# Constants built on the chip by GpSimd, a split first load queue and new orders of work in a fused transformer block on 8 cores

## The diff under test

GpSimd makes the identity, the masks, the distances and the token numbers itself, with affine_select and iota, and the 256 KB of block-diagonal 16 x 16 weights are loaded as 32 KB and spread by four GpSimd multiplies. The tensor of constants is gone; its small columns join the small weights, whose load, with that of tile 0, is issued by ScalarE; the other loads are put in a new order. The q part of the ternary weights is made by comparing with thresholds (two VectorE instructions), and ScalarE sums the magnitudes of the last 320 of the second half's 768 columns. Tile 0 gets its norm weights in the evacuation after the transpose, in `hi_h(0)` and `lo_h(0)`. Ten warm-up matmuls are dropped. The lists of stages of all four engines are reordered throughout; of these the diff below shows the start and one place near the end.

```diff
         def _(sp):
             for k in range(KH):
                 sp.dma_start(wqkv_f[:, k, :], wqkv[:, k, :]).then_inc((ld_wqkv0, ld_wqkv1)[k], 16)
-            sp.dma_start(xs[:, 0, :], x_t[:, 0, :]).then_inc(ld_x0, 16)
-            sp.dma_start(ident, cst[:, C_ID:C_ID + P]).then_inc(ld_id, 16)
-            sp.dma_start(sm[:], small).then_inc(ld_sm, 16)
+            sp.dma_start(xs[:, 1:3, :], x_t[:, 1:3, :]).then_inc(ld_x1, 16)
             sp.dma_start(rw[:, 0:R_B1], rows[:, 0:R_B1].to_broadcast([P, R_B1])).then_inc(ld_norms, 16)
-            sp.dma_start(c[:, C_DIFF:C_END], cst[:, C_DIFF:C_END]).then_inc(ld_c, 16)
-            sp.dma_start(xs[:, 1:3, :], x_t[:, 1:3, :]).then_inc(ld_x1, 16)
+            sp.dma_start(bd_n[:], bdiag).then_inc(ld_bd, 16)
+            sp.dma_start(wproj_f[:], wproj).then_inc(ld_wproj, 16)
+            for to, w in ((wq_n, wq), (wk_n, wk)):
+                sp.dma_start(to[:], w).then_inc(ld_fold, 16)
             sp.dma_start(xs[:, 3:NT, :], x_t[:, 3:NT, :]).then_inc(ld_x, 16)
-            sp.dma_start(wproj_f[:], wproj).then_inc(ld_wproj, 16)
-            for to, w in ((bd, bdiag), (wq_n, wq), (wk_n, wk)):
-                sp.dma_start(to[:], w).then_inc(ld_fold, 16)
...
+            def identity():
+                pool.affine_select(ident[:], ident[:], [[-1, P]], ALU.not_equal, 1.0, base=0,
+                                   channel_multiplier=1).then_inc(c_id, 1)
+
+            def token_numbers():
+                pool.iota(minus_t[:], [[-1, P]], base=0, channel_multiplier=0,
+                          allow_small_or_imprecise_dtypes=True).then_inc(c_tt, 1)
+
+            def distances():
+                pool.iota(diff[:], [[-1, P]], base=0, channel_multiplier=1,
+                          allow_small_or_imprecise_dtypes=True).then_inc(c_diff, 1)
+                pool.wait_ge(c_diff, 1)
+                pool.affine_select(diff[:], diff[:], [[1, P]], ALU.is_ge, 0.0, base=0,
+                                   channel_multiplier=-1).then_inc(c_diff, 1)
+
+            def causal_mask():
+                pool.affine_select(causal[:], ones[:], [[1, P]], ALU.is_ge, 0.0, base=0,
+                                   channel_multiplier=-1).then_inc(c_causal, 1)
+
+            def head_mask():
+                heads = same_head[:].rearrange("p (h d) -> p h d", d=DH)
+                pool.affine_select(heads, ones[:].rearrange("p (h d) -> p h d", d=DH), [[-DH, P // DH], [0, DH]],
+                                   ALU.is_ge, 0.0, base=0, channel_multiplier=1).then_inc(c_head, 1)
+                pool.wait_ge(c_head, 1)
+                pool.affine_select(heads, heads, [[DH, P // DH], [0, DH]], ALU.is_ge, 0.0, base=DH - 1,
+                                   channel_multiplier=-1).then_inc(c_head, 1)
+
+            def block_diagonals():
+                pool.wait_ge(ld_bd, 16)
+                pool.wait_ge(c_head, 2)
+                for m in range(4):
+                    last = pool.tensor_tensor(bd[:, m, :].rearrange("p (h d) -> p h d", d=DH),
+                                              bd_n[:, m, :].unsqueeze(1).to_broadcast([P, P // DH, DH]),
+                                              same_head[:].rearrange("p (h d) -> p h d", d=DH), ALU.mult)
+                last.then_inc(c_bd, 1)
...
+            identity()
+            token_numbers()
+            causal_mask()
+            head_mask()
+            norm_weights()
+            distances()
             pad_values()
             decayed_k(0)
-            norm_weights()
+            block_diagonals()
+            decayed_k(1)
             own_heads(0)
...
+            act.dma_start(xs[:, 0, :], x_t[:, 0, :]).then_inc(ld_x0, 16)
+            act.dma_start(sm[:], small).then_inc(ld_sm, 16)
+
+            def magnitudes():
+                act.wait_ge(ld_wqkv1, 16)
+                act.activation(tern[:, 1, SPLIT:], wqkv_f[:, 1, SPLIT:], ACT.Abs, accum_out=absum[:, 3:4]).then_inc(s_abs1, 1)
...
+                if n == 0:
+                    act.wait_ge(ld_sm, 16)
+                    for k in range(KH):
+                        last = act.activation(h_hi[:, P * k:P * k + P], p_banks(n)[0][:, P * k:P * k + P], ACT.Copy,
+                                              scale=sm[:, S_QKVN + k:S_QKVN + k + 1])
+                    last.then_inc(p_hi, 1)
+                    return
...
+            exp_table()
+            magnitudes()
+            token_decays()
+            hi_h(0)
             scaled_weights(1)
-            exp_table()
             scaled_weights(2)
-            hi_h(0)
             ternary(1)
             ternary(2)
-            token_decays()
             evac_qkv(0)
...
             sum_magnitudes(0)
+            turn_h(0)
             warm_up(2)
-            warm_up(10)
-            turn_h(0)
             warm_up(4)
             project(0)
             turn_h(1)
             warm_up(4)
             turn_h(2)
             turn_qk(0)
-            state_products(0)
             sum_magnitudes(1)
             project(1)
             fold(0)
             project(2)
-            turn_h(3)
+            state_products(0)
             state_products(1)
             turn_qk(1)
+            turn_h(3)
+            state_products(2)
             turn_qk(2)
             fold(1)
...
+            sums_own()
             keep_clock(1)
-            sums_own()
...
-                w = wqkv_f[:, i, :] if i < KH else wproj_f[:].rearrange("p k n -> p (k n)")
+                w = (wqkv_f[:, 0, :], wqkv_f[:, 1, 0:SPLIT], wproj_f[:].rearrange("p k n -> p (k n)"))[i]
                 dve.tensor_reduce(absum[:, i:i + 1], w, AX.X, ALU.add, apply_absolute_value=True).then_inc(s_abs, 1)
+
+            def bounds():
+                count = 3 * D * D
+                dve.wait_ge(s_sum, 1)
+                dve.tensor_scalar(thr[:, 0:1], TA[:, 0:1], -0.5 / count, -0.5e-5, ALU.mult, ALU.min).then_inc(s_thr, 1)
+                dve.tensor_scalar(thr[:, 1:2], TA[:, 0:1], 0.5 / count, 0.5e-5, ALU.mult, ALU.max).then_inc(s_thr, 1)
+
+            def ternary_q():
+                dve.wait_ge(s_thr, 1)
+                dve.tensor_scalar(tern[:, :, 0:D], wqkv_f[:, :, 0:D], thr[:, 0:1], None, ALU.is_lt).then_inc(s_low, 1)
+                dve.wait_ge(s_thr, 2)
+                dve.wait_ge(s_low, 1)
+                dve.scalar_tensor_tensor(out=wqkv_t[:, :, 0:D], in0=wqkv_f[:, :, 0:D], scalar=thr[:, 1:2],
+                                         in1=tern[:, :, 0:D], op0=ALU.is_gt, op1=ALU.subtract).then_inc(s_tern, 1)
...
+            statistics(0)
+            mean_h(0)
             magnitudes(0)
-            magnitudes(1)
-            statistics(0)
-            mean_magnitude(0)
-            mean_h(0)
-            scaled_weights(0)
-            clipped_weights(0)
-            ternary(0)
             centred(0)
             variances(0, 1)
+            magnitudes(1)
+            bounds()
+            mean_magnitude(0)
+            ternary_q()
+            clipped_weights(1)
+            lo_h(0)
+            clipped_weights(2)
+            statistics(1)
+            mean_h(1)
             value_scales(0, 1, 0)
-            clipped_weights(1)
-            clipped_weights(2)
-            lo_h(0)
-            statistics(1)
+            centred(1)
             statistics(2)
-            mean_h(1)
-            centred(1)
             mean_h(2)
             centred(2)
-            statistics(3)
-            statistics(4)
             magnitudes(2)
             lo_h(1)
+            mean_magnitude(1)
+            scaled_weights(3)
+            clipped_weights(3)
+            statistics(3)
             mean_h(3)
+            statistics(4)
+            variances(1, 4)
+            lo_h(2)
+            value_scales(1, 4, 1)
+            mean_h(4)
+            causal_decay()
+            statistics(5)
             centred(3)
-            variances(1, 4)
-            mean_h(4)
-            statistics(5)
-            mean_magnitude(1)
             add_state(0)
-            value_scales(1, 4, 1)
-            lo_h(2)
-            scaled_weights(3)
-            causal_decay()
+            sum_weights()
+            folded_lo(0)
+            add_state(1)
+            mean_h(5)
+            centred(4)
             statistics(6)
-            centred(4)
-            mean_h(5)
             mean_h(6)
-            clipped_weights(3)
+            centred(5)
             statistics(7)
-            folded_lo(0)
             mean_h(7)
-            sum_weights()
-            add_state(1)
+            add_state(2)
             variances(4, 8)
+            lo_h(3)
             value_scales(4, 8, 2)
-            ternary(3)
-            lo_h(3)
-            add_state(2)
             folded_lo(1)
...
+def constants(small, core):
+    p = np.arange(P)[:, None]
+    a = small.copy()
+    a[:, S_IOTA:S_IOTA + E] = np.arange(E)
+    a[:, S_EVEN:S_EVEN + 1] = p // DH % 2 == 0
+    a[:, S_ODD:S_ODD + 1] = p // DH % 2 == 1
+    a[:, S_REV:S_REV + 1] = p - P
```

(92 more changed lines are left out.)

582 lines of the change are left out of this document (289 added, 293 removed).

## The program it belongs to

```python
x = x + attn_a(layernorm(x))   # ternary weights, 16 heads, chunks of 128 with a decayed state
x = x + ffn(layernorm(x))      # 8 experts, top 2
x = x + attn_b(layernorm(x))   # q, k as products of two features; chunks of 64, a state, per-head RMS norm
x = x + ffn(layernorm(x))

# attn_a
h = rmsnorm(x, qkv_norm_w)
scale = 1.0 / clip(mean(abs(w)), 1e-05)
qkv = h @ (clip(round(w * scale), -1, 1) / scale).T
# per chunk of 128: scores = q k^T * exp(-s (t - u)) for u <= t, plus q * exp(-s t) times the state S;
# S = exp(-128 s) S + (k * exp(-s (128 - t)))^T v
out = rmsnorm(rmsnorm(out, norm_w), proj_norm_w) @ ternary(proj_w).T
# attn_b
q = (q @ fq1_w.T + fq1_b) * (q @ fq2_w.T + fq2_b)   # k in the same way, 16 x 16 weights, the same for all heads
# ffn
probs = softmax(x @ router_w + router_b); gates = top 2, normalised
y = sum_e gates_e * gelu(x @ expert_w[e] + expert_b[e]); out = y @ out_w + out_b
```

## Where the time went without the edit

| what | value |
|---|---|
| time, median of 3 | 179.0 us (178.7 to 180.98) |
| profiled execution's own time | 181.32 us |
| its span, slowest core (core 5) | 179.5 us |
| spans of the other cores | 175.8 to 179.3 us |
| granted clock, cores 0 to 7 | 0.988, 1.0, 1.0, 0.999, 1.0, 0.99, 0.997, 1.0 |
| PE busy | 168.3 us (94%) |
| DVE busy | 142.9 us (80%) |
| ACT busy | 86.9 us (48%) |
| POOL busy | 62.2 us (35%) |
| DMA moved | 8.36 MB |
| warm-up matmuls on the tile of ones (L841) | 72 instructions, 11.3 us |

### One profiled run, no edit

One profiled execution on the slowest core, in us unless ns is written; L12 is line 12 of the kernel. 1 busy time (PEld: TensorE's weight loads), 2 busy tenths in 40 slices (PEclk: granted clock), 3 DMA queues, 4 the chain that ended last, 5 costly groups with the idle time before them and its releaser, 6 DMA issues.

```text
span 179.5 us, 4296 instructions; the slowest of 8 cores (175.8 to 179.5 us)
## 1 busy us (share of the span) xinstructions
PE 168.3 (94%) x1526; PEld 147.2 (82%) x1526; DVE 142.9 (80%) x411; ACT 86.9 (48%) x216; POOL 62.2 (35%) x95
## 2 busy tenths in 40 slices
PE   7999897589899999999999999999999999999893
PEld 7998895488787988988989888888888877897682
DVE  1697985978999898999898989897876986834480
ACT  2298799736756456565053145233352526233240
POOL 5002459939882222330061246142321341101000
PEclk9999999969999999999999999999999999999999
DMA  6899997000000000000000000000000000000000
GB/s 175 184 300 214 326 330 245 12 0 4 0 5 0 0 2 4 0 0 4 4 2 2 4 0 0 0 4 0 2 4 0 0 0 4 0 4 2 0 0 29
DMA packets 4116, 8.36 MB, mean 47 GB/s; under 512 B 512, under 2 KB 1920, under 8 KB 3840
## 3 DMA queue, kind: packets, MB, share of 16 engines
q1 hardware_dynamic: 4096, 8.10, 15.7%
HBM read 7.96 MB, written 0.13 MB: 45 GB/s over the span
## 4 chain that ended last, share of the span: by engine, by line
PE 69%; issue 10%; DMA 5%; SPq 4%; ACT 4%; DVE 4%; POOL 1%; POOLq 0%; DVEq 0%; ACTq 0%
PE EX L1092 26%; PE KB L1158 7%; DMA wk_n<-in_wk 5%; PE EX L938 4%; PE TT L1135 3%; PE TT L958 3%; PE TT L1014 2%; PE GB L1211 2%; PE GB L899 2%; PE TT L947 2%; SPq L279 2%; PE TT L982 2%; PE TT L1030 1%; PE TT L1103 1%; PE TT L874 1%
## 5 line engine op out<-in xcount | busy, mean ns | idle before, releaser
L1651 DVE SCALAR_TENSOR_TENSOR wk_n<-hb,gates,wk_n 128x256 f32<-128x256 f32 x56 | 28.0, 501 | 2.7 <-issue 0.3
L611 ACT ACTIVATE hb<-EX 128x512 f32<-128x512 f32 x35 | 20.4, 595 | 18.0 <-PE EX L1092 17.0
L1092 PE MATMUL EX<-we_hi,x_hi 128*128 128x512 f32 x68 | 22.2, 408 | 0.0
L1092 PE MATMUL EX<-we_lo,x_hi 128*128 128x512 f32 x68 | 21.4, 395 | 0.0
L1092 PE MATMUL EX<-we_hi,x_lo 128*128 128x512 f32 x68 | 21.3, 395 | 0.0
L1092 PEld LDWEIGHTS EX<-we_hi,x_lo 128*128 128x128 f32 x68 | 12.8, 188 | 3.1
L1092 PEld LDWEIGHTS EX<-we_lo,x_hi 128*128 128x128 f32 x68 | 12.8, 188 | 3.1
L342 POOL TENSOR_TENSOR rs_f<-mv_f,mhalf 128x1 f32<-128x1 f32 x9 | 5.0, 552 | 23.9 <-DVE mv_f L1562 23.9
L841 PE MATMUL S<-ones 128*128 128x128 f32 x72 | 11.3, 324 | 1.0 <-POOL mhalf L295 1.0
L338 POOL TENSOR_TENSOR r2m<-u,mhalf 128x1 f32<-128x1 f32 x8 | 5.6, 704 | 18.7 <-DVE u L1515 18.6
L1092 PEld LDWEIGHTS EX<-we_hi,x_hi 128*128 128x128 f32 x68 | 11.2, 189 | 1.1
(11 more groups left out here) (310 smaller groups left out, 486.1 us busy)
## 6 DMA issues: line engine op xcount, KB each, us to landing
we_f<-in_wexp SPq DMA_DIRECT2D x2, 1024.0 KB, 13.9
wqkv_f<-in_wqkv SPq DMA_DIRECT2D x2, 384.0 KB, 3.7
rw<-in_rows SPq DMA_DIRECT2D x1, 644.0 KB, 16.1
xs<-in_x SPq DMA_DIRECT2D x1, 640.0 KB, 10.0
sbd<-in_wlast SPq DMA_DIRECT2D x2, 256.0 KB, 7.4
kT<-in_wlast SPq DMA_DIRECT2D x2, 256.0 KB, 8.5
c<-in_cst SPq DMA_DIRECT2D x1, 266.5 KB, 5.8
xs<-in_x SPq DMA_DIRECT2D x1, 256.0 KB, 6.6
```

The lines of the kernel that those rows point to most:

```text
L611: act.activation(hb[:, g, :], EX[:, g % 2, :], ACT.Gelu_apprx_tanh).then_inc(f_gelu, 1)
L1092: last = pe.matmul(EX[:, g % 2, :], h[:, P * k:P * k + P], w[:, k, group(g)], start=(k == 0 and i == 0), stop=(k == KH - 1 and i == 2))
L1651: dve.scalar_tensor_tensor(out=acc[:, e % 2, :], in0=h, scalar=gates[:, e:e + 1], in1=acc[:, (e + 1) % 2, :], op0=ALU.mult, op1=ALU.add).t ...
```

## Expected

TensorE was taken to bound the kernel from about 36 us on, so only an earlier start counts: 2.5 us of about 3.7 us survive, 179.0 - 2.5 = 176.5 us, between 174.0 and 179.3 us 8 times in 10.

## On the chip

The kernel now needs 1.7% more time.

| what | before | after |
|---|---|---|
| time, median | 179.88 us (178.7 to 180.98, 4 runs) | 182.87 us (182.6 to 183.02, 4 runs) |
| ratio to before | 1 | 1.0166, 95% interval 1.0083 to 1.0248 |
| span of the slowest core | 179.5 us | 181.2 us |
| median span of the eight cores | 177.05 us | 180.35 us |
| DMA moved | 8.36 MB | 7.80 MB |

The kernel became slower by 1.7%. The median core lost 3.3 us, the slowest one only 1.7 us: before, cores 0 and 5 set the time. They began the first product of scores and decays 1 us later than the median core, and then lost another 1.1 and 1.5 us where the granted clock fell to 0.5 for a while between 34 and 41 us (mean clock 0.988 and 0.990); after, the clock is low on seven cores, mostly in the first 20 us.

A forecast was written before the change was run, and what follows sets the result against it.

The forecast's parts named there:

- First projection: Start of the kernel: threshold form and earlier transpose shorten the chain to the projection, which began at 11.63 us; 0.7 us taken.
- Second and third projections, fold: Before 18.68 us: tiles 1 and 2 and the fold's weights load before tiles 3 on, about 0.5 MB dropped; up to 3 us.
- The other side: First 36 us give nothing: late identity and masks or a stage waiting for tiles 3 to 7; 183 us, slower by over 2% 0.07.
- the waits of some 4 us: On VectorE and TensorE later: waits the new orders would open if the first 36 us gave nothing; about 183 us.
- What survives to the end: Until TensorE is full: 2.5 us of about 3.7 us survive, VectorE and GpSimd being busy from 30 to 36 us; tail unchanged.

## Looking back

### Why the prediction was wrong: two waits side by side at the start

**The cause.** The kernel became slower mainly because its first 32 us became longer: the first product of scores and decays began at 31.6 us instead of 29.1 us (medians over the cores). Two things did that, and each hid most of the repair of the other. First, the load of the norm weights, which reads one row of 1 KB 128 times, landed 3.2 us behind the load ahead of it instead of 0.9 us, and the loads behind it came late. Tiles 3 to 7, which the change also puts behind the weights of the projection and of the fold, landed at 19.5 us instead of 13.6 us; with the norm weights read from 128 copies they landed at 16.4 us, so about half of their delay is that load's and the rest goes with their new place. Second, GpSimd's 1.80 us memset of the padding values, which now waits for the small weights, ran beside VectorE's threshold compare, which took 1.72 us instead of the 0.47 us it takes undisturbed, and made the first projection late; on seven cores TensorE then did part of it, or what follows it, at the lower clock, which made the second one later still. With the memset alone put early the compare was short again, but VectorE waited 0.8 to 3.1 us for tiles 3 to 7 on all eight cores: the kernel took 184.02 us (ratio 1.0214, beside 1.0166 of the whole change), which is no gain. With the norm weights alone read from copies no core waited for these tiles, but the first projection stayed late (13.4 us). In one batch on the same chip, the kernel after but for a 64-byte load took 183.14 us, with the norm weights alone read from copies it took 182.95 us, and with both edits 181.63 us; the median spans over all their executions were 180.6, 179.6 and 177.7 us. The first product began at 31.6 us with the memset alone put early, at 31.0 us with the copies alone, and at 28.8 us with both, which is below the 29.1 us of the kernel before.

**First projection: forecast 0.7 us earlier, measured 1.0 us later** (median; 2.5 us on the slowest core). The prediction counted on the threshold form to shorten the chain and did not ask what GpSimd would be doing at that time. Even with both repairs the projection began at 11.8 us, 0.1 us earlier than before, as the sums start later: the sum over the second half of the weights began at 7.8 us instead of 6.1 us (medians), behind tile 0's statistics and the later weights. The Trainium skill, SBUF — State Buffer, section "SBUF: two separate sides", says that VectorE and GpSimd share one pair of ports as an exclusive lock: of two instructions that need it, the one that starts first keeps it for its whole length. The traces agree: the compare ended 0.28 us after the memset did on core 5 (10.56 + 1.72 against 10.20 + 1.80 us), and where the memset met the centring of tile 0 instead, that took 1.93 us instead of 0.34 us.

**Second and third projections, fold: forecast up to 3 us earlier, measured 1.4, 1.7 and 1.2 us later** (medians; on the slowest core the second projection began at 19.20 us against 16.33 us, the fold at 20.71 us against 18.68 us). This is the step that failed most, and it failed twice.

Its size came from the waits of core 5, and most cores had no such wait to lose. Before, on six of the eight cores the second projection followed the first after 3.9 us, and on six the fold followed the second projection after 1.5 us, as on core 2:

```profile
12.18 0.36 PE L899 MATMUL GB<-wqkv_t,h_hi 128*128 128x256 f32 x1 [0.18 <-issue]
16.05 0.36 PE L899 MATMUL EX<-wqkv_t,h_hi 128*128 128x256 f32 x1
17.57 0.61 PE L874 MATMUL TT<-bd,wq_n 128*128 128x128 f32 x4
```

On core 5 the two steps took 4.7 and 2.35 us. With both repairs, where these loads came in time, they took 3.8 and 1.5 us on all eight cores, and the second projection and the fold came 0.6 and 0.8 us earlier than before (medians): that is what there was to be had, not 3 us.

Its direction came from reckoning landings by bytes and place in the queue: 0.5 MB less, needed loads first. But the loads ran more slowly: between 4.5 and 13.5 us the cores moved 216 and 306 GB/s per slice before and 159 and 201 GB/s after (means of the eight cores). With the norm weights read from copies it was 224 and 271 GB/s, which is what shows that this load held the queue. In the kernel after, the second projection waited for no load; it was late because the first one was, and on seven cores because of the clock (below).

**The other side: forecast as a reordered stage that waits for tiles 3 to 7, at 183 us.** That is close to what happened: five cores of the kernel after show this wait, 0.2 to 0.8 us long. On core 1 VectorE reached tile 3 only at 19.94 us, and the row names the load as the last wait:

```profile
19.94 0.43 DVE L1539 BATCH_NORM_STATS2 st_a<-xs 128x6 f32<-128x256 f32 x1 [0.73 <-DMA xs<-in_x]
```

The prediction held this for unlikely. It had the place right, but not that a load of 128 KB could cost 3 us, and it took the constants on GpSimd for the danger; all but the distances, which waited for the small weights, were ready by 3.3 us on core 5. That the time came out near 183 us is in part luck: the waits of some 4 us that were to add up later are not what made it.

**What survives to the end.** That whatever happens before TensorE is full is handed on is right. On every core of the kernel after, and of the one with both repairs, it took 148.6 to 148.7 us from the start of the first product of scores and decays to the end of the span; before, it took 147.8 to 148.1 us on the six cores with an undisturbed clock. So the start holds 2.5 us of the median core's 3.3 us, and some 0.7 us lies behind it, where the prediction put nothing. With the loads and all four lists as before it was 148.4 to 148.7 us on seven cores, so on balance at most 0.2 us of this is the orders'. But that balance is of a gain and a loss. Counted from the same first product, VectorE begins the last search for the top 2 of a sequence tile (the eighth unit) at 107.1 to 107.2 us after and at 107.2 to 107.4 us before (the same six cores); from there to the search of the ninth unit it takes 31.3 us on every core after, 30.3 us on every core before, and 30.3 to 30.4 us wherever the old lists are back. So the new orders cost 1.0 us between the last two units and win it nearly back ahead of them; which of the moved stages does it was not tested.

**Rivals.** The new orders: with the loads and all four lists as before the kernel took 184.45 us, and 184.21 us with the loads alone. The second queue: back on one queue it took 184.23 us; the weights came 0.7 us earlier, but tile 0 came 1.8 us later. The Trainium skill, DMA: Bandwidth & Descriptors, section "Issuing engines are not separate DMA queues", says that all issuing engines share the same 16 DMA engines and their transfers interleave; the traces agree, by these 0.7 and 1.8 us.

The clock is a part of the late start. Seven cores show it low in the first 20 us, and the first projection on core 5 was done at the lower of the two levels (1.2 instead of 2.4 GHz; its matmuls took 0.41 us each instead of 0.28 us). TensorE had been idle for most of the time from 6.4 to 9.5 us ahead of it. From the first to the second projection it took 4.9 to 5.2 us on these seven cores and 3.8 us on core 1, which kept the full clock. The price shows best on cores 3 (lower clock) and 4 (full clock) of the kernel with the norm weights alone read from copies, where the compare took 1.73 us on both:

```profile
13.73 0.55 PE L963 MATMUL GB<-wqkv_t,h_hi 128*128 128x256 f32 x1 [1.41 <-DVE h_lo L1574]
18.67 0.36 PE L963 MATMUL EX<-wqkv_t,h_hi 128*128 128x256 f32 x1
32.08 1.21 DVE L1598 TENSOR_TENSOR pr<-EX,decay 128x1024 f32<-128x1024 f32 x1
```

```profile
13.62 0.36 PE L963 MATMUL GB<-wqkv_t,h_hi 128*128 128x256 f32 x1 [2.37 <-DVE h_lo L1574]
17.42 0.36 PE L963 MATMUL EX<-wqkv_t,h_hi 128*128 128x256 f32 x1
30.79 1.21 DVE L1598 TENSOR_TENSOR pr<-EX,decay 128x1024 f32<-128x1024 f32 x1
```

The first projections are 0.1 us apart, the first products 1.3 us. But the clock is not the whole: core 1 had it in full throughout in both kernels and went from 177.1 to 180.5 us, and with the memset alone put early five cores had it in full and took 178.6 to 181.9 us.

```profile
core 1: 177.1 us, clock 1.000
```

That row is of the kernel before, the next one of the kernel after (spans and granted clock of the cores):

```profile
core 1: 180.5 us, clock 1.000
```

The change also leaves out ten warm-up matmuls (72 instructions before, 52 after). Putting them back was not tested; but they are left out of the kernel with both repairs too, and there the first projection ran at the full clock on all eight cores.

**Still open.** Why the same broadcast load takes 0.9 us before and about 3 us in each changed kernel that has it. Neither its place in the queue (put back, 3.5 us) nor the tensor of constants declared ahead of it (2.9 us) brought the old time back. And with both repairs the kernel is still slower than before: the ratio is 1.0091 with an interval from 1.0039 to 1.0144, some 1.6 us on the slowest core. Over all executions of that batch the median span is 177.7 us against 176.75 us, 1.0 us more, of which 0.7 us is the stretch behind the first product; the rest lies with the slowest cores.

### What to carry to other kernels

When a queue of loads feeds the start, compare the landings in the two traces load by load before moving anything: a load that lands far behind the one ahead of it for its size is the suspect, whatever its size. Before a cheap fill is moved on GpSimd, look at what VectorE does at that time. And when a repair shortens its own instruction but not the time, keep it and look for the wait beside it: here one repair gave 0 to 0.2 us and the pair 1.5 us of time, 2.9 us of the median span. And before a wait is priced from the slowest core, look whether the other cores have it: here the wait that was to be removed stood on two or three of eight.

### What the runs showed of the hardware that was not expected

A load that reads one 1 KB row 128 times landed about 3 us behind the load ahead of it (2.9 to 3.8 us between the medians in eight kernels), and 128 rows of 1 KB landed 0.3 to 0.5 us behind it in the same place; yet in the kernel before the same read took 0.9 us. Fewer bytes (7.80 instead of 8.36 MB) therefore came more slowly.

A GpSimd memset of 2048 columns, which reads nothing, lengthened the VectorE instruction that ran beside it by a factor of 3.7 to 5.7 (0.47 to 1.72 us, 0.34 to 1.93 us). Not every VectorE instruction was: the sum of 448 columns of magnitudes took 0.61 us beside the memset and 0.62 us without it.

The cores of one execution differed in clock with the same program: in the kernel with the norm weights read from copies, the first projection of core 3 ran at the lower level and that of core 4 at the full one, and it cost core 3 some 1.2 us by the first product.
